# Queries, scores and the result's sum moved to other places of an interleaved turn

**Trace summary.** The page is one execution under the profiler, slowest core; times in us unless marked ns, Lnnn a source line. Parts: engine busy times, 40 slices in busy tenths (PEclk is TensorE's granted clock), DMA queues, the critical chain, the costliest instruction groups (busy, mean ns, idle before and its releaser), DMA issues.

```text
span 293.5 us, 4894 instructions
## 1 busy us (share of the span) xinstructions
PE 279.1 (95%) x1531; PEld 235.1 (80%) x1531; DVE 238.7 (81%) x716; ACT 177.5 (60%) x291; POOL 110.7 (38%) x119
## 2 busy tenths in 40 slices
PE   7899789999999999999999999999999999999990
PEld 3598678888888888888888888888888888778990
DVE  3977898869997798869898798878898678768845
ACT  2688255583477645592576645593565734686980
POOL 4434363325413473324613463325713434203601
PEclk9999999999999999999999999999999999999997
DMA  6569200101101020010201020010200020000101
GB/s 169 194 257 355 76 0 3 36 1 41 32 0 36 0 71 0 4 32 15 56 0 36 0 71 0 0 36 0 71 0 0 0 71 1 2 0 0 39 0 40
DMA packets 14908, 12.83 MB, mean 44 GB/s; under 512 B 912, under 2 KB 13200, under 8 KB 14896
## 3 DMA queue, kind: packets, MB, share of 16 engines
q1 hardware_dynamic: 13648, 9.46, 10.3%
q0 software_dynamic: 864, 2.88, 2.9%
q10 hardware_dynamic: 384, 0.33, 0.6%
HBM read 10.57 MB, written 2.10 MB: 43 GB/s over the span
## 4 chain that ended last, share of the span: by engine, by line
PE 76%; ACT 11%; DVE 7%; issue 2%; DMA 2%; POOL 0%; SPq 0%; DVEq 0%; POOLq 0%
PE bank L411 23%; PE bank L412 23%; PE bank L384 9%; PE bank L394 5%; PE bank L366 3%; ACT L604 3%; PE bank L357 3%; PE bank L370 2%; ACT gelu_t L660 2%; DMA att<-in_att_w 2%; ACT qk_t L604 1%; ACT h_hi L662 1%; PE bank L474 1%; ACT z_t L668 1%; PE bank L402 1%
## 5 line engine op out<-in xcount | busy, mean ns | idle before, releaser
L660 ACT ACTIVATE gelu_t<-bank,vec 128x512 f32<-128x512 f32 (+1 forms) x72 | 47.2, 655 | 49.6 <-PE bank L412 49.0
L411 PE MATMUL bank<-h_hi,ffn_hi 128*128 128x512 f32 (+1 forms) x180 | 66.0, 375 | 0.0
L412 PE MATMUL bank<-h_lo,ffn_hi 128*128 128x512 f32 (+1 forms) x180 | 64.6, 367 | 0.0
L411 PE MATMUL bank<-g_hi,ffn_hi 128*128 128x512 f32 (+1 forms) x144 | 51.5, 367 | 0.0
L412 PE MATMUL bank<-g_lo,ffn_hi 128*128 128x512 f32 (+1 forms) x144 | 51.3, 366 | 0.0
L1083 POOL TENSOR_TENSOR rstd_x<-arg_x,minus_half 128x4 f32<-128x4 f32 (+1 forms) x17 | 22.1, 1303 | 49.3 <-DVE arg_x L756 43.0
L652 ACT ACTIVATE silu_h<-bank,vec 128x512 f32<-128x512 f32 (+1 forms) x36 | 23.0, 642 | 29.2 <-PE bank L412 29.1
L411 PEld LDWEIGHTS bank<-h_hi,ffn_hi 128*128 128x128 f32 x180 | 34.0, 189 | 6.2 <-issue 1.5
L412 PEld LDWEIGHTS bank<-h_lo,ffn_hi 128*128 128x128 f32 x180 | 34.0, 189 | 4.7
L1113 POOL TENSOR_SCALAR h_hi<-silu_h 128x512 fp32r<-128x512 f32 (+1 forms) x36 | 26.4, 735 | 24.3 <-DVE silu_h L892 24.3
L912 DVE TENSOR_TENSOR h_lo<-gelu_t,h_hi 128x512 fp32r<-128x512 f32 (+1 forms) x36 | 25.9, 733 | 11.7 <-ACT h_hi L662 11.6
(11 more groups left out here) (123 smaller groups left out, 546.9 us busy)
## 6 DMA issues: line engine op xcount, KB each, us to landing
ffn<-in_ffn_w SPq DMA_DIRECT2D x5, 512.0 KB, 5.6
ffn_hi<-in_ffn_w POOLq DMA_DIRECT2D x5, 512.0 KB, 5.4
x_res<-in_x SPq DMA_DIRECT2D x8, 256.0 KB, 2.9
x_in<-in_x SPq DMA_DIRECT2D x7, 256.0 KB, 2.6
out_x<-y_out SPq DMA_DIRECT2D x7, 256.0 KB, 2.4
att<-in_att_w SPq DMA_DIRECT2D x1, 320.0 KB, 5.5
ffn<-in_ffn_w SPq DMA_DIRECT2D x1, 256.0 KB, 7.2
ffn_hi<-in_ffn_w POOLq DMA_DIRECT2D x1, 256.0 KB, 8.2
```

The costliest lines, as they stand in the source:

```text
L411: pe.matmul(ps, ffn_hi[:, w], hi, start=start, stop=False)
L412: return pe.matmul(ps, ffn_hi[:, w], lo, start=False, stop=stop)
L660: act.activation(gelu_t[:, m, s], bank[b0 + m][:, s], ACT.Gelu, scale=col(scale + m))
```

**Timings so far.**

| what | value |
|---|---|
| time of the profiled execution | 295.26 us |
| its span | 293.5 us |
| granted TensorE clock, mean share of full speed | 0.993 |
| TensorE busy | 279.1 us, 95% of the span |
| VectorE busy | 238.7 us, 81% |
| ScalarE busy | 177.5 us, 60% |
| GpSimd busy | 110.7 us, 38% |
| chain that ended last: TensorE, ScalarE, VectorE | 76%, 11%, 7% |

**Reference program.**

```python
# attention, on xn = layernorm(layernorm(x))
v, gate = split(silu(xn @ W_h + b_h))            # 256 columns each
qk = silu(xn @ W_qk + b_qk)
quad_q, lin_q, quad_k, lin_k = qk * gamma + beta  # four heads
attn = relu(quad_q @ quad_k.T / 32 + bias) ** 2   # inside a group of 32
out = attn @ v + lin_q @ (lin_k.T @ v / 256)      # the second over a row of 256
x1 = x + layernorm((gate * out) @ W_out + b_out + layernorm(x))
# feed-forward, on layernorm(x1)
h = silu(w1 @ xn1 * s1) * (w2 @ xn1 * s2)
h = gelu(h1 @ h * sh1)                            # first hidden layer
h = gelu(h2 @ h * sh2)                            # second hidden layer
y = x1 + layernorm(w3 @ h * s3)
```

**Modification.** On ScalarE the activation of the queries of chunk i + 1 (`activations_qk`) goes from behind the second layer's gelus to a place between the two layers' gelus; the weighing of the linear scores goes ahead of the second layer's last gelu. On TensorE the queries are projected ahead of the second hidden layer, the scores (`similarities`, `linear_scores`) run ahead of that layer's last block, one half of the linear scores now in bank 7, and the two gate projections take other places. VectorE's and GpSimd's steps are put in an order to match: VectorE multiplies by the gate and takes the statistics of x in the turn before, GpSimd makes the heads ahead of the root for x1, and sums the result of chunk i - 2 and keeps x1 of chunk i - 1 behind the roundings of h0. The first and last steps of those loops are written out.

```diff
@@ -251,6 +251,9 @@
 
         def sim_bank(i):
             return (B_TOK, B_SAME0)[i] if isinstance(i, int) and i < 2 else B_SIM
+
+        def other_bank(i):
+            return B_OTHER if isinstance(i, int) and i < 2 else B_TOK
 
         def same_bank(i):
             return B_SAME if follows_another(i) else B_SAME0
@@ -363,7 +366,7 @@
 
                 pe.wait_ge(lin_heads, i + 1)
                 for t in range(TILES):
-                    last = pe.matmul(bank[B_OTHER][:, cols(t)], head_t[:, LIN_K, cols(t)],
+                    last = pe.matmul(bank[other_bank(i)][:, cols(t)], head_t[:, LIN_K, cols(t)],
                                      head_t[:, LIN_Q, cols(t ^ 1)], start=True, stop=True)
                 last.then_inc(other_ps, 1)
                 for t in range(TILES):
@@ -539,25 +542,24 @@
                         turn_x_hat(i + 1)
                     first_hidden_layer(f, with_lo, WHOLE, range(2, KF))
                     if ahead:
-                        pe.wait_ge(xt_hi_set, i + 2)
-                        pe.wait_ge(xt_lo_set, i + 2)
-                        project_gate(i + 1, [0])
+                        project_qk(i + 1)
                     second_hidden_layer(f, with_lo, WHOLE, range(KF - 1))
-                    if not ahead:
+                    if ahead:
+                        similarities(i + 1)
+                        linear_scores(i + 1)
+                    else:
                         turn_x1_hat(i)
                     second_hidden_layer(f, with_lo, WHOLE, [KF - 1])
                     if ahead:
-                        project_qk(i + 1)
+                        project_gate(i + 1, [0])
                     last_layer(f, range(KF - 1), with_lo)
                     if ahead:
                         project_v(i + 1, range(TILES // 2))
                         last_layer(f, [KF - 1], with_lo)
                         project_v(i + 1, range(TILES // 2, TILES))
-                        pe.wait_ge(qk_set, i + 2)
+                        project_gate(i + 1, [1])
+                        pe.wait_ge(other_set, i + 2)
                         turn_z(f, range(TILES), B_TOK)
-                        similarities(i + 1)
-                        linear_scores(i + 1)
-                        project_gate(i + 1, [1])
                         turn_x1_hat(i)
                         mix(i + 1)
 
@@ -631,7 +633,7 @@
 
             def weigh_other_tile(i):
                 act.wait_ge(other_ps, i + 1)
-                act.mul(other_tile, bank[B_OTHER][:, :].rearrange("p (r t q) -> p r t q", r=ROWS, t=2),
+                act.mul(other_tile, bank[other_bank(i)][:, :].rearrange("p (r t q) -> p r t q", r=ROWS, t=2),
                         1.0 / ROW).then_inc(other_set, 1)
 
             def sum_ffn_low(p):
@@ -715,16 +717,18 @@
                 if ahead:
                     round_x_hat(i + 1)
                 gelus(i - 1, h1_ps, C_SH1, g1_hi, g1_hi_set, blocks=range(2, KF))
+                if ahead:
+                    activations_qk(i + 1)
                 gelus(i - 1, h2_ps, C_SH2, g2_hi, g2_hi_set, blocks=range(KF - 1))
-                if not ahead:
+                if ahead:
+                    weigh_other_tile(i + 1)
+                else:
                     round_x1_hat(i)
                 gelus(i - 1, h2_ps, C_SH2, g2_hi, g2_hi_set, blocks=[KF - 1])
                 if ahead:
-                    activations_qk(i + 1)
+                    activations_gate(i + 1, [0])
                     scale_z(i - 1)
                     activations_v(i + 1)
-                    activations_gate(i + 1, [0])
-                    weigh_other_tile(i + 1)
                     activations_gate(i + 1, [1])
                     round_x1_hat(i)
 
@@ -990,6 +994,8 @@
             x1_normalize(0)
             x_normalize(1)
             low_x1_hat(0)
+            x_statistics(2)
+            gate_mix(1)
 
             def low_gelu1(f, m):
                 low_gelu(f, m, g1_hi, g1_lo, g1_hi_set, g1_lo_set)
@@ -997,11 +1003,8 @@
             def low_gelu2(f, m):
                 low_gelu(f, m, g2_hi, g2_lo, g2_hi_set, g2_lo_set)
 
-            def step(i, ahead):
+            def step(i, ahead, two_ahead=False):
                 f = i - 1
-                if ahead:
-                    x_statistics(i + 1)
-                gate_mix(i)
                 gated_layer(f)
                 if ahead:
                     x_normalize_twice(i + 1)
@@ -1016,29 +1019,34 @@
                 low_gelu1(f, 3)
                 x1_statistics(i)
                 if ahead:
+                    quadratic_heads(i + 1)
                     x_normalize(i + 1)
                     low_gelu2(f, 0)
+                    bias_similarities(i + 1)
                     low_gelu2(f, 1)
+                    square_relu(i + 1)
+                    low_gelu2(f, 2)
+                    weigh_same_tile(i + 1)
                     x1_normalize(i)
+                    low_gelu2(f, 3)
+                    if two_ahead:
+                        x_statistics(i + 2)
+                    z_statistics(f)
+                    low_x1_hat(i)
+                    gate_mix(i + 1, [0])
+                    z_normalize(f)
+                    gate_mix(i + 1, [1])
                 else:
                     x1_normalize(i)
                     low_gelu2(f, 0)
                     low_gelu2(f, 1)
-                low_gelu2(f, 2)
-                if not ahead:
+                    low_gelu2(f, 2)
                     low_x1_hat(i)
-                low_gelu2(f, 3)
-                if ahead:
-                    quadratic_heads(i + 1)
-                    z_statistics(f)
-                    bias_similarities(i + 1)
-                    square_relu(i + 1)
-                    weigh_same_tile(i + 1)
-                    z_normalize(f)
-                    low_x1_hat(i)
-
-            with dve.Fori(1, CHUNKS - 1) as i:
-                step(i, True)
+                    low_gelu2(f, 3)
+
+            with dve.Fori(1, CHUNKS - 2) as i:
+                step(i, True, True)
+            step(CHUNKS - 2, True)
             step(CHUNKS - 1, False)
             (fa, a), (fb, b) = HALVES
             gated_layer(fa, a)
@@ -1146,22 +1154,28 @@
             keep_x1(0)
             add_b_out(1)
 
-            def step(i, ahead):
+            root_x(2)
+
+            def step(i, first=False, ahead=True, two_ahead=True):
+                round_h0(i - 1)
+                if not first:
+                    make_out(i - 2)
+                    keep_x1(i - 1)
+                root("att", i)
                 if ahead:
-                    root_x(i + 1)
-                round_h0(i - 1)
-                root("att", i)
+                    linear_heads(i + 1)
                 root("x1", i)
                 if ahead:
                     add_b_out(i + 1)
-                    linear_heads(i + 1)
+                    if two_ahead:
+                        root_x(i + 2)
                     root("ffn", i - 1)
-                    make_out(i - 1)
-                    keep_x1(i)
-
-            with pool.Fori(1, CHUNKS - 1) as i:
-                step(i, True)
-            step(CHUNKS - 1, False)
+
+            step(1, first=True)
+            with pool.Fori(2, CHUNKS - 2) as i:
+                step(i)
+            step(CHUNKS - 2, two_ahead=False)
+            step(CHUNKS - 1, ahead=False)
             (fa, a), (fb, b) = HALVES
             round_h0(fa, a)
             round_h0(fb, b)
```

**After the run.** The edit hardly moved the run time (+0.45%).

The changed kernel took 296.77 us (median of 9 runs, 296.24 to 298.45) against 295.49 us before (9 runs): a ratio of 1.0045, 95% interval 1.0031 to 1.006. It is slower.

The account below looks back on a forecast made before the run. TensorE, busy for 95% of the span, was taken as the bound where the change acts. Removed holes less a format-switch cost gave about 0.4 us in each of six turns, 2.4 us: 293.2 us predicted, between 291.8 and 295.4.

Parts of the forecast that it names:

- The gain on TensorE: Small holes in TensorE's stream between the values' last products and the scores' end: about 0.4 us in each of six turns.
- The wait for z: On TensorE, the turning of z waits for ScalarE's z, following by 0.45 us instead of 0.12: 0.33 us removed.
- the scores: On TensorE, heads ready before the linear scores remove 0.10 us, and perhaps 0.1 more goes at the similarities' start.
- the second layer, left and entered again for them: On TensorE, entering and leaving the second layer with another number format costs about 0.1 us, an estimate.
- The price of ScalarE's two extra table loads: Silu between Gelus: two loads of 1.28 us a turn, delaying the second layer's first gelu 0.7 us, hidden by products.
- the forecast's own sum: ScalarE before the second layer's first gelu: 2.59 us idle against 3.25 for loads and activation, so 0.7 us later.
- the sentence that VectorE and GpSimd have as much work as before, off the path: On VectorE and GpSimd: unchanged work, off the path; no time was put on it.
- The rival named, late gelus or a late residual: Loads delay last gelu or z, or residual's load holds up x1: 0.5 us a turn lost, 298.6 us; slower: 0.11.

**Why the prediction was right and wrong.**

The forecast was 293.2 us, faster, and the kernel took 296.77, slower. The main cause: GpSimd's sum of the result, moved directly behind its last rounding of h0 (the first hidden layer's input), runs at the moment in which VectorE subtracts that rounding from h0 to get the remainder. Both read SBUF, VectorE's instruction with two operands, and it took 1.77 us instead of 0.69. TensorE waits for the remainder in the first hidden layer and then for the turned x, whose normalization on VectorE took 1.40 us instead of 1.11 beside GpSimd's copy of x1, moved with the sum: 0.73 us a turn (4.46 + 0.41 us against 3.79 + 0.35). With sum and copy delayed until VectorE takes statistics, and nothing else altered, the kernel took 293.37 us; with this move alone made on the kernel before, 300.33 us against 295.27.

- The gain on TensorE, forecast as 0.4 us a turn, nearly came: with the sum delayed, turns 2 to 6 took 33.17 us against 33.50, 0.33 us each. Two of its terms were too small, one on each side. The wait for z went as forecast (0.33 us); the scores gave 0.29 us and not 0.2; the second layer, left and entered again for them, gave back more than the 0.1 estimated (7.51 us for its 32 products in the changed kernel, before 7.26).
- The price of ScalarE's two extra table loads, forecast as hidden, was right. With the queries activated by a Gelu, without those loads, the kernel took 296.74 us. The gelu behind the loads came 1.41 us later in the turn, not 0.7; with the sum delayed it came 0.69 later, at 18.26 us, so the forecast's own sum holds and the rest was the late first layer.
- The step that failed is the sentence that VectorE and GpSimd have as much work as before, off the path. The work was the same, but its place was not: the sum was put beside a VectorE instruction that TensorE waits for. The term was missing from the sum, at about 0.55 us (33.72 - 33.17) in each of turns 2 to 6 and 0.5 in the last one (23.37 - 22.85): some 3.3 us, more than the gain of the rest. It is less than the 0.73 us a turn above, since the delayed sum costs a little in its later place. The trace of before held a sign of it: GpSimd's first rounding of a turn takes 0.62 us, and the next, which starts while VectorE is at a remainder, 0.91 us.
- The rival named, late gelus or a late residual, is not what cost the time: without the loads nothing was won, and VectorE's addition of the residual starts at 153.66, 0.60 us behind the start of the instruction before it, without a wait for the residual's load. The forecast gave a slower kernel a chance of 0.11, but for this mechanism and not for the one that came.
- Turn 1 of the changed kernel agrees: it has no sum to make, and it became 0.66 us shorter while all others became longer.
- About 0.4 us of the difference lies outside the span. It is there in each kernel with the new order (2.2 us outside it), and not in the one with the sum alone moved (300.45 us with a span of 298.6). What makes it was not tried.

**What to carry to other kernels.**

When work moves on an engine that is off the critical path, ask what it will run beside: a sum that GpSimd started just before VectorE combined two operands of the same memory delayed VectorE by 1.08 us, most of the sum's 1.29. Work queued directly behind the instruction that releases the other engine is likely to start ahead of what was released: here the sum did so all 18 times, by 0.06 to 0.07 us. Where a chain goes back and forth between the two engines, as roundings and remainders do, put GpSimd's bulk work beside VectorE work that showed no loss here, by a wait if needed: the statistics (0.87 us with the sum beside them and without) or a product that takes one operand from PSUM (0.75 us with a rounding beside it and without). One operand alone is no guarantee: the normalization of x took 0.29 us more beside the copy of x1. Putting such work back where it was is no cure when the order around it has changed: with the sum at the end of the turn again the kernel took 296.20 us. The place is to be read from the new trace.

**What the runs showed of the hardware.**

In these traces an instruction of VectorE that reads two operands from SBUF does not run at a lower rate beside a GpSimd instruction that started first: it waits until that one ends. Started 0.06 to 0.07 us behind a sum of 1.29 us, it ended 0.55 us behind the sum's end; it lasted 1.76 to 1.78 us all 18 times, in the changed kernel, in the one with the sum alone moved and in the one without the loads. Started 0.07 us behind a rounding of 0.62 us, in the kernel with the sum put back, it lasted 1.08 us and ended 0.54 us behind the rounding's end: the longer GpSimd instruction adds its own extra length. The sum itself took 1.28 to 1.30 us beside the remainder and beside the statistics alike. It goes by who starts first: in the changed kernel the GpSimd rounding that starts 0.28 us behind a VectorE remainder takes 0.89 us, and the one with none running 0.62. In the first turn of two kernels, where a rounding and a remainder started within 0.01 us of each other, it was once the rounding that took 1.18 us and the remainder 0.69, and once the remainder 1.15 and the rounding 0.62. The statistics, with one operand, took 0.87 us beside the sum, as without it; the normalization of x, also with one tensor operand, took 1.40 us beside GpSimd's copy of x1 and 1.11 without it, and no run shows what sets the two apart.

The Trainium skill (SBUF — State Buffer, "🎯 Summary: rules for kernel authors") states this rule: a VectorE instruction with two SBUF inputs and a GpSimd one that reads SBUF exclude each other, and the second to issue blocks until the first is finished. The traces agree, with the 1.77 and 0.89 us above, but for some 0.14 us: the blocked remainder ends 0.55 us behind the sum, and alone it takes 0.69.
